# Third attention of a graph network kernel: masking moved into the softmax arithmetic, eight products dropped, blocks in another order

**Trace summary.** How to read it: one execution, slowest core, us unless ns; L and a number is a source line. 1 busy time by engine, 2 the same in 40 slices (tenths; PEclk the granted TensorE clock), 3 DMA queues, 4 the chain that set the end, 5 groups by cost and what they waited for, 6 DMA issues and landing times.

```text
span 475.8 us, 7062 instructions
## 1 busy us (share of the span) xinstructions
PE 452.6 (95%) x2281; PEld 283.4 (60%) x2281; DVE 300.6 (63%) x641; ACT 194.5 (41%) x386; POOL 141.0 (30%) x155
## 2 busy tenths in 40 slices
PE   6999999998688999999999999999999999999995
PEld 2533366665657999444444788665755886444442
DVE  6779999989869774569404635858896400664015
ACT  5779766665349772122110344424331331011110
POOL 4298044443461017000001626545510450000000
PEclk9999999999889999999999999999999999999999
DMA  7800000000035006074400000001003100000002
GB/s 259 312 0 1 1 3 0 2 3 0 2 137 220 1 2 232 34 277 164 128 27 0 1 0 1 1 0 64 26 1 137 40 1 0 1 0 0 0 1 88
DMA packets 13602, 25.82 MB, mean 54 GB/s; under 512 B 896, under 2 KB 1280, under 8 KB 13568
## 3 DMA queue, kind: packets, MB, share of 16 engines
q1 hardware_dynamic: 13568, 25.38, 15.0%
HBM read 24.33 MB, written 1.05 MB: 53 GB/s over the span
## 4 chain that ended last, share of the span: by engine, by line
PE 75%; DVE 16%; issue 3%; ACT 2%; DVEq 2%; DMA 0%; POOL 0%; POOLq 0%; SPq 0%; ACTq 0%
PE ring L1297 25%; PE banks L1498 6%; PE ring L1303 4%; PE ring L1336 4%; PE ring L1621 3%; PE banks L1559 3%; PE banks L1637 3%; PE ring L1637 3%; PE ring L1720 3%; PE banks L1438 2%; PE banks L1547 2%; DVE HH L895 2%; PE ring L1407 2%; DVE W_SD L978 2%; DVE X L940 2%
## 5 line engine op out<-in xcount | busy, mean ns | idle before, releaser
L1297 PE MATMUL ring<-G,WA 128*128 128x512 f32 x160 | 70.2, 593 | 1.2 <-DVE HH L1124 0.9
L1297 PEld LDWEIGHTS ring<-G,WA 128*128 128x128 f32 x160 | 29.8, 190 | 36.1 <-issue 35.6
L484 POOL TENSOR_TENSOR A_SD<-A_SD,HH 128x128 f32 x64 | 33.4, 522 | 56.4 <-ACT HH L670 46.2
L1438 PE MATMUL banks<-RB,WB 128*128 128x128 f32 x256 | 45.6, 306 | 0.0
L621 ACT ACTIVATE sd<-mv,eps 128x1 f32<-128x1 f32 x32 | 9.4, 294 | 84.6 <-DVE mv L1098 84.6
L520 POOL TENSOR_TENSOR RB<-X,vec 128x512 f32<-128x512 f32 x8 | 10.0, 1274 | 99.9 <-DVE X L1120 73.0
L1438 PEld LDWEIGHTS banks<-RB,WB 128*128 128x128 f32 x256 | 37.5, 208 | 0.0
L1124 DVE TENSOR_TENSOR HH<-ring,RB 128x512 f32<-128x512 f32 x10 | 6.9, 692 | 48.0 <-PE ring L1297 42.9
L607 ACT ACTIVATE WA<-ring 128x512 f32<-128x512 f32 x42 | 24.2, 591 | 30.8 <-PE ring L1303 30.8
L1242 DVE TENSOR_REDUCE G<-ring 128x256 f32<-128x2048 f32 x8 | 18.3, 2291 | 24.1 <-PE ring L1621 24.1
L895 DVE TENSOR_REDUCE HH<-banks 128x6 f32<-128x768 f32 x32 | 29.2, 953 | 5.0 <-PE banks L1362 4.9
(11 more groups left out here) (210 smaller groups left out, 941.3 us busy)
## 6 DMA issues: line engine op xcount, KB each, us to landing
WA<-in_wqkv SPq DMA_DIRECT2D x2, 1024.0 KB, 8.0
WB<-in_wo SPq DMA_DIRECT2D x2, 1024.0 KB, 8.1
WC<-in_w SPq DMA_DIRECT2D x2, 1024.0 KB, 7.6
G<-in_w SPq DMA_DIRECT2D x1, 2048.0 KB, 12.9
G<-in_w SPq DMA_DIRECT2D x2, 1024.0 KB, 6.7
WA<-in_xT SPq DMA_DIRECT2D x4, 256.0 KB, 4.4
WA<-in_wqkv SPq DMA_DIRECT2D x4, 256.0 KB, 4.6
vec<-in_g SPq DMA_DIRECT2D x4, 256.0 KB, 7.5
```

The costliest lines, as they stand in the source:

```text
L484: pool.tensor_tensor(win, win, cnt_g[:, q, :, :], ALU.add).then_inc(group_added, 1)
L1297: last = nc.tensor.matmul(t[:, :], lhs(k), rhs_(k), start=(k == 0), stop=(k == n_k - 1))
L1438: last = nc.tensor.matmul(weights, src_wide[:, slot_, q, :, j], weight_hot[:, slot_, q, :, j], start=False, stop=(j == 1), skip_group_chec ...
```

**Starting point.**

| What | Value |
|---|---|
| median of 3 runs | 478.35 us (477.74 to 478.57) |
| the profiled execution, its own time | 477.59 us |
| its span | 475.8 us |
| TensorE busy, whole span | 452.6 us (95%) |
| VectorE busy, whole span | 300.6 us (63%) |
| mean granted TensorE clock | 0.992 |
| scores of the first and the last unit begin | 278.06 and 340.71 us |
| scores of one unit on TensorE | 1.93 us |
| a K block, a Q block, a V block on TensorE | 3.77, 1.73 and 3.63 us |
| VectorE waits for the scores (L1242), 8 units | 24.1 us |

**Computes.**

```python
q = (x @ Wq + bq).reshape(N, H, HEAD)
k = (x @ Wk + bk).reshape(N, H, HEAD)
v = (x @ Wv + bv).reshape(N, H, HEAD)
scores = jnp.einsum('nhd,mhd->nhm', q, k) / np.sqrt(HEAD)
adj = jnp.zeros((N, N), jnp.float32).at[edge_index[0], edge_index[1]].set(1.0)
scores = jnp.where(adj[:, None, :] == 0, -1000000000.0, scores)
attn = jax.nn.softmax(scores, axis=1)
attn_out = jnp.einsum('nhm,mhd->nhd', attn, v).reshape(N, D_OUT)
attn_out = attn_out @ Wo + bo
h1 = _layer_norm(x + attn_out, g1, be1)
ff = jax.nn.relu(h1 @ W1 + b1) @ W2 + b2
return _layer_norm(h1 + ff, g2, be2)
```

**Change tried.**

`NADJ` holds 2^123 (`FAR`) in place of 1/8. VectorE adds it to the largest score of a pair, so that without an edge every head's exponential is 0; the sum gets 2^-40 in the logarithm (`floor`), the share is the larger of NADJ and the inverse sum, and the weighting takes the larger of the exponential and 2^-126 (`LEAST`) before it multiplies, which gives 2^-126 * 2^123 = 1/8. The products with NADJ are gone. The blocks of K, Q and V are made in another order (Q earlier, V later, each V block one unit later), GpSimd adds V's bias at other places, and the product with V comes four units after the scores, directly behind the scores of the unit instead of behind the blocks.

```diff
--- before.py
+++ after.py
@@ -32,6 +32,8 @@
 AT_QUERIES = 7
 AHEAD = 3
 NEG = -1000000000.0
+FAR = 2.0 ** 123
+LEAST = 1.0 / H / FAR
 EPS = 1e-05
 SCALE = HD ** -0.5
 R = 4
@@ -41,8 +43,8 @@
 
 UNIT_HEADS = [0, 2, 1, 3, 4, 6, 5, 7]
 LATER_TURNED = {1: 2, 2: 3}
-INSIDE = [[("K", 1), ("Q", 0)], [("K", 2), ("Q", 1)], [("K", 3), ("V", 0)], [("Q", 2), ("Q", 3), ("V", 1)],
-          [("V", 2)], [("V", 3)], [], []]
+INSIDE = [[("K", 1), ("Q", 0)], [("K", 2), ("Q", 1)], [("K", 3), ("Q", 2)], [("Q", 3), ("V", 0)], [("V", 1)],
+          [("V", 2)], [("V", 3)], []]
 INSIDE_BANK = {("K", 1): 0, ("Q", 0): 2, ("K", 2): 1, ("Q", 1): 3, ("K", 3): 0, ("V", 0): 1, ("Q", 2): 2, ("Q", 3): 3,
                ("V", 1): 2, ("V", 2): 3, ("V", 3): 2}
 INSIDE_ORDER = [name for names in INSIDE for name in names]
@@ -208,6 +210,7 @@
         ident = sb("ident", [P, P])
         ones_row = sb("ones_row", [1, P])
         eps = sb("eps", [P, 1])
+        floor = sb("floor", [P, 1])
         st = sb("st", [P, STAT_SLOTS, 8])
         mv = sb("mv", [P, STAT_SLOTS, 2])
         sd = sb("sd", [P, STAT_SLOTS, 1])
@@ -355,6 +358,8 @@
         log_ready = sem("log_ready")
         inverse_ready = sem("inverse_ready")
         notadj_ready = sem("notadj_ready")
+        floor_set = sem("floor_set")
+        top_raised = sem("top_raised")
         out_stored = sem("out_stored")
 
         block = ctx.enter_context(nc.Block())
@@ -476,6 +481,7 @@
             pool.tensor_copy(ident_16[:, :], ident[:, :]).then_inc(consts, 1)
             pool.memset(ones_row[:, :], 1.0).then_inc(consts, 1)
             pool.memset(eps[:, :], EPS).then_inc(consts, 1)
+            pool.memset(floor[:, :], 2.0 ** -40).then_inc(floor_set, 1)
             def add_counts(g, q, base):
 
                 pool.wait_ge(count_ready, g + 1)
@@ -548,7 +554,7 @@
                 pool.wait_ge(x_ready, NB + b + 1)
                 resid(RB[:, b, :], X[:, b, :], "bo2")
             for b in range(NB):
-                pool.tensor_scalar(NADJ[:, b, :], A_DS[:, b, :], 0.0, 1.0 / H, ALU.is_equal,
+                pool.tensor_scalar(NADJ[:, b, :], A_DS[:, b, :], 0.0, FAR, ALU.is_equal,
                                    ALU.mult).then_inc(notadj_ready, 1)
 
             def add_values(m):
@@ -557,8 +563,8 @@
 
             pool.wait_ge(loads["bv2"], 16)
             for u in range(NU - 1):
-                if 4 <= u < 6:
-                    add_values(u - 2)
+                if u >= 3:
+                    add_values(u - 3)
                 pool.wait_ge(soft_exp, u + 1)
                 if u >= 2:
                     pool.wait_ge(soft_ready, u - 1)
@@ -566,8 +572,6 @@
                 link(pool.tensor_tensor(t, e[:, 0:4, :], e[:, 4:8, :], ALU.add))
                 link(pool.tensor_tensor(t[:, 0:2, :], t[:, 0:2, :], t[:, 2:4, :], ALU.add))
                 pool.tensor_tensor(t[:, 0, :], t[:, 0, :], t[:, 1, :], ALU.add).then_inc(soft_sum, 1)
-                if 2 <= u < 4:
-                    add_values(u - 2)
             pool.wait_ge(loads["b22"], 16)
             pool.wait_ge(h_ready, 2 * NB)
             for b in range(NB):
@@ -774,8 +778,11 @@
 
             def invert(u):
 
+                if u == 0:
+                    act.wait_ge(floor_set, 1)
                 act.wait_ge(soft_sum, u + 1)
-                act.activation(sum_tree[:, u % 2, 3, :], sum_tree[:, u % 2, 0, :], ACT.Ln).then_inc(log_ready, 1)
+                act.activation(sum_tree[:, u % 2, 3, :], sum_tree[:, u % 2, 0, :], ACT.Ln,
+                               bias=floor[:, :]).then_inc(log_ready, 1)
                 act.wait_ge(log_ready, u + 1)
                 act.activation(sum_tree[:, u % 2, 3, :], sum_tree[:, u % 2, 3, :], ACT.Exp,
                                scale=-1.0).then_inc(inverse_ready, 1)
@@ -1233,14 +1240,18 @@
             link(dve.tensor_scalar(cnt_d[:, :], cnt_d[:, :], 1.0, None, ALU.max))
             link(dve.reciprocal(rc[:, 1, :], cnt_d[:, :]))
 
-            def edges_of(u):
-                return A_DS[:, u % NB, u // NB * UN:(u // NB + 1) * UN]
+            def no_edges(u):
+                return NADJ[:, u % NB, u // NB * UN:(u // NB + 1) * UN]
 
 
             def center(u):
                 wait_full(dve, ("ST", u, H // 2 - 1))
                 link(dve.tensor_reduce(top, ring_all[:, :, :].rearrange("p r (i n) -> p n (r i)", n=UN), AX.X,
                                        ALU.max))
+                if u < NB:
+                    dve.wait_ge(notadj_ready, u + 1)
+                dve.tensor_tensor(top, top, no_edges(u), ALU.add).then_inc(top_raised, 1)
+                dve.wait_ge(top_raised, u + 1)
                 if 4 <= u < NU - 1:
                     dve.wait_ge(head_done, H - 1 + u - 3)
                 if u == NU - 1:
@@ -1254,10 +1265,10 @@
 
                 e = sT[:, u % 4, :, :]
                 dve.wait_ge(inverse_ready, u + 1)
-                link(dve.scalar_tensor_tensor(out=share, in0=edges_of(u), scalar=0.0, in1=sum_tree[:, u % 2, 3, :],
-                                              op0=ALU.is_gt, op1=ALU.mult))
-                dve.tensor_tensor(e, e, share.rearrange("p (h n) -> p h n", h=1).broadcast_to([P, H, UN]),
-                                  ALU.mult).then_inc(soft_ready, 1)
+                link(dve.tensor_tensor(share, no_edges(u), sum_tree[:, u % 2, 3, :], ALU.max))
+                dve.scalar_tensor_tensor(out=e, in0=e, scalar=LEAST,
+                                         in1=share.rearrange("p (h n) -> p h n", h=1).broadcast_to([P, H, UN]),
+                                         op0=ALU.max, op1=ALU.mult).then_inc(soft_ready, 1)
                 dve.wait_ge(soft_ready, u + 1)
 
             for u in range(NU):
@@ -1586,23 +1597,16 @@
 
                 return bank[2 * half + j // 2][:, j % 2 * UN:(j % 2 + 1) * UN]
 
-            def others_out(u):
-                m, half = u % NB, u // NB
-                pe.wait_ge(values_ready, NB + m + 1)
-                pe.wait_ge(notadj_ready, m + 1)
-                for j in range(H // 2):
-                    nc.tensor.matmul(out_of(j, half), cols(VB, m, j), NADJ[:, m, half * UN:(half + 1) * UN],
-                                     start=(m == 0 and j % 2 == 0), stop=False, skip_group_check=True)
-
             def heads_out(u):
                 m, half = u % NB, u // NB
                 if half == 0:
-                    others_out(u)
+                    pe.wait_ge(values_ready, NB + m + 1)
                 pe.wait_ge(soft_ready, u + 1)
                 for h in range(H):
                     last = nc.tensor.matmul(out_of(h // 2, half)[h % 2 * HD:(h % 2 + 1) * HD, :],
                                             VB[:, m, h * HD:(h + 1) * HD], sT[:, u % 4, UNIT_HEADS.index(h), :],
-                                            start=False, stop=(m == NB - 1), skip_group_check=True)
+                                            start=(m == 0 and h // 2 % 2 == 0), stop=(m == NB - 1),
+                                            skip_group_check=True)
                     if m == NB - 1 and h % 4 == 3:
                         last.then_inc(out_full, 1)
                 if m < NB - 1:
@@ -1647,20 +1651,17 @@
                 scores(u)
                 if u == 0:
                     wait_emptied(pe, ("X2T", NB - 1))
+                if u >= NB:
+                    heads_out(u - NB)
                 if u == NU - 1:
-                    for later in range(NB + 1, NU):
-                        others_out(later)
+                    heads_out(NB)
                 if u == NU - 1:
                     pe.wait_ge(loads["wo2"], 16)
                     side_product(0)
                 for name in INSIDE[u]:
                     inside(name)
-                if u >= 3:
-                    heads_out(u - 3)
-                if u == NU - 2:
-                    others_out(NB)
             side_product(1)
-            for u in range(NU - 3, NU):
+            for u in range(NB + 1, NU):
                 heads_out(u)
             def late_part(b, t, part):
                 for k in range(part * NB // 2, (part + 1) * NB // 2):
```

**After the run.** Change in run time: -0.34%.

The changed kernel takes 476.38 us (475.05 to 478.75, 8 runs) against 478.25 us before (477.09 to 478.82, 8 runs): ratio 0.9966, 95% interval 0.9953 to 0.9980, so 1.6 us faster, and 1.0 to 2.2 us by the interval. Measured again, beside the last experiments, it stood at 476.2 against 477.37 us, ratio 0.9981 (0.9964 to 0.9998).

A forecast was written before the change was run, and what follows sets the result against it. TensorE set the pace before; VectorE was to become the limit from unit 2 on. Unit 7's reduction 5.5 us earlier, minus 1.2 us on the way to the last weighting, gives 4.3 us faster: 474.0 us, range 471.3 to 476.9.

The forecast's parts named there:

- VectorE's unit of 7.95 us as the new limit: Third attention: from unit 2 on VectorE sets the pace, 7.95 us a unit with gaps, against TensorE's about 7.4.
- The collisions, 0.5 to 0.8 us a unit from unit 3 on: Third attention: VectorE's new addition may meet GpSimd's sum tree, 0.5 to 0.8 us a unit, making units 8.5 to 8.7.
- the 34.3 of the sum (303 to 337.3): Third attention: four units of about 8.6 us, from unit 3's reduction near 303 us to unit 7's near 337.3.
- unit 3's reduction near 303 us: Third attention: counted on from the first scores, VectorE starts reducing unit 3's scores near 303 us.
- The slower outcome that the prediction feared: VectorE stalls behind GpSimd passes, unit over 9.8 us, TensorE's clock drops: about 480 us; slower by over 0.2% given 0.07.
- The way from unit 7's reduction to the last weighting, 1.2 us longer: End of the attention: VectorE's path, 15.4 us before, gains one addition (0.45) and some contention, about 1.2 us.
- The feed-forward behind it as before: After the last weighting: the second half's output, norms and feed-forward follow unchanged, with no gain or loss.

The follow-up runs named there:

- the last experiments: Changed kernel rerun, 476.2 us; changed kernel with spare TensorE products in idle time, 475.33 us; those plus later sum trees of units 0 and 1, 473.3 us.

**Why the prediction missed the size of the gain.**

The prediction was 474.0 us (471.3 to 476.9), 4.3 us faster; the kernel became faster, by 1.6 to 1.9 us (ratio 0.9966, 476.38 us against 478.25). The direction held, and so did VectorE as the new limit; the size did not, because the collisions of VectorE with GpSimd begin two units earlier than the prediction had them.

**The main cause of the outcome.** The change takes 15 us of TensorE's work out of the third attention, and the stage becomes only 2.4 us shorter, because VectorE becomes the limit and the change gives VectorE more to do. Measured from the first unit's reduction to VectorE's first operation behind the last weighting, the stage took:

| Kernel | Stage, us | Step | Whole kernel, us |
|---|---|---|---|
| before | 77.98 | | 478.25 |
| NADJ products dropped, nothing else | 74.51 | -3.47 | 475.79 |
| and blocks, bias additions and V products in the new order | 71.18 | -3.33 | 472.44 |
| and the mask in VectorE's arithmetic: the changed kernel | 75.58 | +4.40 | 476.38 |

The second and the third kernel give pairs without an edge nothing instead of 1/8. The times of the whole kernels come from two sets of runs, in which the kernel before stood at 478.25 and 477.88 us; the ratios to it are 0.9955, 0.9895 and 0.9966. The last step is the masking on VectorE: with VectorE's arithmetic of before and the rest of the change left as it is, the kernel took 472.4 us (ratio 0.9895). So the masking took back 4.4 us, about two thirds of what the dropped products and the new order had brought (6.8 us). This is a net figure: the addition of NADJ with its gaps makes VectorE's unit 7.95 us instead of 7.5, and it shifts the starts, so that VectorE's operations are held by GpSimd; with the arithmetic of before, GpSimd was held instead, and VectorE's unit grew to between 8.35 and 8.79 us from unit 4 on by waiting for what GpSimd delivered late.

**VectorE's unit of 7.95 us as the new limit: right.** With GpSimd's addition of V's bias left out, four units in a row took 7.95 us each, and with the collisions of units 1 and 2 removed unit 2 took 7.97. That the share and the weighting count, though they lie outside the loop of the ring (scores, reduction, subtraction, next scores), was shown by the same kernel: its stage was 3.08 us shorter, 473.6 us in all. The max-and-multiply weighting costs the same 2.29 us as the plain multiplication when nothing holds it.

**The collisions, 0.5 to 0.8 us a unit from unit 3 on: right in kind and nearly in size, wrong in where they begin.** Units 3 to 6 took 8.73 us in the mean against 8.5 to 8.7 forecast: 34.9 us for the four, against the 34.3 of the sum (303 to 337.3), so 0.6 us more. But the prediction counted no collision in units 1 and 2 and put unit 3's reduction near 303 us: that is the time at which unit 2 began before, 295.05, and one free unit of VectorE, 7.95. It started at 304.77, in a stage that began 0.24 us earlier, so 2.0 us late. In units 1 and 2 the addition of NADJ took 1.43 us instead of 0.42, since a sum of GpSimd's had begun 0.11 us ahead of it, and this delayed the next unit both times: in unit 1 through the ring, since the next scores waited for the subtraction behind the addition, and in unit 2 on VectorE itself. This was the step that failed: the collisions of the addition in units 1 and 2, put at nothing, cost 2.0 us. With the first two sum trees started some tenths of a us later, and no work removed, both additions took 0.42 to 0.43 us and the stage was 1.99 us shorter: 474.2 us for the kernel, ratio 0.9927, which is 3.5 us of the 4.3 forecast (its stage was 4.4 us shorter than before, and 1.7 us were lost behind it in its trace).

**Which partner collides.** The prediction priced its 0.5 to 0.8 us a unit as the new addition meeting the sum tree. From unit 3 on that did not happen: VectorE was first by 0.2 us, took 0.42 us, and GpSimd lost 0.08. What was held there was the share or the weighting behind the addition of V's bias, by 0.96, 0.62, 0.92 and 0.61 us. That the price still fitted from unit 3 on is in part luck: another operation paid it. The slower outcome that the prediction feared, a unit over 9.8 us, did not come; the longest took 8.97 us.

**The way from unit 7's reduction to the last weighting, 1.2 us longer: too much.** It took 15.85 us against 15.38 before, only the added operation, with no collision at all. This 0.7 us went the other way. Together: 4.3 - 2.0 - 0.6 + 0.7 = 2.4 us, which is what the stage shows (77.98 - 75.58).

**The feed-forward behind it as before: right in the traces, open in the medians.** From the end of the stage to the end of the span it was 117.6 us before and 117.6 in both traces of the changed kernel. But the interval of the measured gain is 1.0 to 2.2 us, a little under 2.4. In traces of three kernels whose stage ended early, it was 119.3 us: 12 products behind the stage took 7.11 us instead of 5.42, and in all three the granted clock was 0.50 for part of that time, after TensorE had been idle for much of the time before. In the kernel with VectorE's arithmetic of before this adds up: a stage 6.8 us shorter, 1.7 us lost behind it, and 5.0 us gained by the ratio. Both profiles of the changed kernel fell on executions without it (475.05 and 475.18 us, where the medians are 476.38 and 476.2). Spare products in the idle time gave 475.33 us beside 476.2, but no clear difference in the median of the kernel with the later sum trees (ratios 0.9921 and 0.9927, each to about 0.002 to 0.003). That the clock can fall there is shown; its share of the missing half us is not. Over all 18 executions of the changed kernel the mean granted clock was 0.994 in the four fastest and 0.976 in the two slowest, but this mean does not say where it fell, and the traces also differ ahead of the attention, where nothing was changed: unit 0's reduction starts between 279.50 and 281.68 us.

The lock that the traces show is the one that the Trainium skill, "SBUF — State Buffer", section "Who interferes with whom", describes: a VectorE instruction with two SBUF inputs contends with a GpSimd instruction that reads SBUF, and one with at most one SBUF input, outside the two-port modes, does not. The traces agree on both sides: the subtraction, which reads the ring in PSUM and one SBUF operand, took 2.29 us beside running GpSimd sums in units 1 to 7, and the additions with two SBUF operands took up to 1.43 us instead of 0.42.

**What to carry to other kernels.**

When work is moved from the engine that sets the pace to one that waits, first compute the other engine's whole unit, instructions outside the loop included: here VectorE's own unit was 7.5 us with the arithmetic of before, so it had 1.7 us of room in a unit of 9.2 us. These 1.7 us of TensorE's freed time a unit were all there was to have, and the mask used part of them. Then lay VectorE's operations with two SBUF operands against GpSimd's by start times: which one begins first decides who pays. Here a start 0.11 us too late cost 1.0 us, nearly the whole rest of the other's instruction, and a later start of GpSimd, which had slack, cost nothing. The new order, which spreads TensorE's blocks over the intervals between units and moves the bias additions and the products with V, was worth 3.3 us of the stage on top of the dropped products, about as much as those alone (3.5); the new order by itself was not run.

**What the runs showed of the hardware.**

- Between VectorE and GpSimd, with two SBUF operands each, the first to start holds the other for nearly all of its instruction, and it works in both directions: VectorE's weighting of 2.29 us took 3.25 when GpSimd's addition of 1.35 us had begun 0.24 us ahead, and GpSimd's addition of 1.27 us took 2.75 when the weighting had begun 0.66 us ahead.
- The time lost was 0.13 to 0.15 us less than the recorded rest of the other's instruction, in both directions: VectorE lost 1.01 of 1.15 us, 0.96 of 1.11 and 0.61 of 0.75 in the changed kernel, GpSimd 1.48 of 1.63 us with VectorE's arithmetic of before. So the very end holds nobody: an addition that started at 316.03 us took 0.42 us, though a GpSimd sum was recorded until 316.15.
- The same idle time of TensorE was followed by different clocks: the twelve products behind the attention took 5.42 us in the changed kernel and 7.11 us in the one with the later sum trees, with 2.60 and 2.59 us of idle time right ahead of them and the same TensorE instructions before.
